# The coupling network's first layer from three partial products, with the mean and the residual added by transfers

**Trace summary.** One profiled execution on the slowest core, in us unless ns is written; L12 is line 12 of the kernel. 1 busy time (PEld: TensorE's weight loads), 2 busy tenths in 40 slices (PEclk: granted clock), 3 DMA queues, 4 the chain that ended last, 5 costly groups with the idle time before them and its releaser, 6 DMA issues.

```text
span 812.3 us, 16571 instructions; the slowest of 8 cores (806.3 to 812.3 us)
## 1 busy us (share of the span) xinstructions
PE 719.4 (89%) x5932; PEld 573.7 (71%) x5932; DVE 656.2 (81%) x937; ACT 547.2 (67%) x1082; POOL 44.5 (5%) x83
## 2 busy tenths in 40 slices
PE   0579997699999999999999999999999999999840
PEld 0134335488888888888878888888888888888720
DVE  1696640578989898989898989898989898988765
ACT  0125212387878787878787979797979797979641
POOL 5000000000101010101010101010101010100000
PEclk9989998899999999999999999999999999999965
DMA  8999923002231323232312222222222232320111
GB/s 147 315 286 223 309 97 117 1 2 58 71 102 65 106 61 106 64 106 65 106 65 104 67 96 75 98 73 94 77 88 82 71 100 76 95 104 35 71 52 52
DMA packets 13278, 80.82 MB, mean 99 GB/s; under 512 B 2064, under 2 KB 2064, under 8 KB 4112
## 3 DMA queue, kind: packets, MB, share of 16 engines
q1 hardware_dynamic: 12480, 75.06, 28.4%
q0 software_dynamic: 720, 4.72, 4.0%
HBM read 67.68 MB, written 16.81 MB: 104 GB/s over the span
## 4 chain that ended last, share of the span: by engine, by line
PE 60%; ACT 22%; issue 9%; DVE 5%; DMA 3%; ACTq 1%; DVEq 0%; SPq 0%
PE pb L845 20%; PE pb L875 14%; PE pb L878 9%; PE pb L801 6%; PE pb L855 5%; ACT h L423 5%; ACT h L406 4%; ACT Gb L458 3%; DMA xr<-x_n 3%; ACT L406 2%; PE pb L821 2%; PE pb L833 2%; ACT Vs L416 1%; ACT L458 1%; ACT sret L450 1%
## 5 line engine op out<-in xcount | busy, mean ns | idle before, releaser
L845 PE MATMUL pb<-h,w2b 128*128 128x256 bf16 x1536 | 181.2, 277 | 19.7 <-ACT h L423 19.4
L845 PEld LDWEIGHTS pb<-h,w2b 128*128 128x128 bf16 x1536 | 150.5, 99 | 45.9 <-issue 27.1
L423 ACT ACTIVATE h<-pre,svec_s 128x256 bf16<-128x256 f32 x256 | 116.8, 526 | 49.3 <-DVE pre L663 45.6
L875 PE MATMUL pb<-svb,wtsb 128*128 128x256 bf16 x1024 | 134.1, 274 | 1.0
L821 PE MATMUL pb<-xnb,w1b 128*128 128x256 bf16 x1024 | 123.1, 272 | 0.0
L875 PEld LDWEIGHTS pb<-svb,wtsb 128*128 128x128 bf16 x1024 | 99.5, 98 | 17.4 <-issue 5.4
L821 PEld LDWEIGHTS pb<-xnb,w1b 128*128 128x128 bf16 x1024 | 98.9, 97 | 15.7 <-issue 2.1
L430 ACT ACTIVATE h<-pb,svec_s 128x256 bf16<-128x256 f32 x192 | 79.2, 479 | 36.9 <-PE pb L845 35.2
L878 PE MATMUL pb<-xnb,diag 128*128 128x256 bf16 x640 | 91.6, 273 | 0.0
L833 PE MATMUL pb<-xnb,w1b 128*128 128x256 bf16 x512 | 87.3, 272 | 0.0
L615 DVE TENSOR_TENSOR_SCAN scanb<-a_s,carry,xn 128x256 f32<-128x256 f32 x128 | 84.0, 733 | 0.1
(11 more groups left out here) (106 smaller groups left out, 969.8 us busy)
## 6 DMA issues: line engine op xcount, KB each, us to landing
xn<-x_t SPq DMA_DIRECT2D x16, 1024.0 KB, 6.6
xr<-x_t SPq DMA_DIRECT2D x16, 1024.0 KB, 11.6
y_t<-xr SPq DMA_DIRECT2D x16, 1024.0 KB, 3.9
xr<-x_n SPq DMA_DIRECT2D x7, 1024.0 KB, 20.7
sret<-w_ret_t SPq DMA_DIRECT2D x4, 1024.0 KB, 30.0
MR<-scr_stats SPq DMA_DIRECT2D x14, 256.0 KB, 8.3
Zb<-x_n SPq DMA_DIRECT2D x3, 1024.0 KB, 12.0
Gb<-x_n SPq DMA_DIRECT2D x3, 1024.0 KB, 5.8
```

Source lines behind the costliest of these rows:

```text
L423: act.activation(out=h1[0][:, 2 * j + m, :], in_=pre[:, n % 4, m, :], func=AF.Gelu, bias=svec[:, SV_B1 + 2 * j + m:SV_B1 + 2 * j + m + 1]) ...
L845: i = pe.matmul(out=bank[:, m * TT:(m + 1) * TT], lhsT=w2b[:, cc, e * P:(e + 1) * P], rhs=h1[c == 0][:, cc, :], start=(cc == 0), stop=(cc ...
L875: pe.matmul(out=o, lhsT=wtsb[:, c, e * P:(e + 1) * P], rhs=svb[:, c, :], start=(c == 0), stop=False)
```

**Old kernel.**

| what | value |
|---|---|
| time, median of 2 runs | 811.27 us (811.04 to 811.5) |
| time of the profiled execution | 813.88 us |
| its span on the slowest core | 812.3 us |
| spans of the eight cores | 806.3 to 812.3 us |
| TensorE matmuls busy | 719.4 us (89%) |
| VectorE busy | 656.2 us (81%) |
| ScalarE busy | 547.2 us (67%) |
| GpSimd busy | 44.5 us (5%) |
| two successive loads of `xn` issued (one tile of the loop) | 482.55 and 523.32 us |
| mean traffic | 99 GB/s |

**Reference program.**

```python
def _twist(x):
    o_r, o_i, p_r, p_i = jnp.split(x, 4, axis=-1)
    return jnp.concatenate([p_r, -p_i, -o_r, o_i], axis=-1)

xn = _layernorm(x)                                   # x: 8 x 4096 x 1024
# recurrent part, per channel over time
s = a * s + (1.0 - a) * xt                           # scan
y_ret = einsum('tbd,ed->tbe', S, W) + b
y_loc = depthwise_conv5(xn, conv_w) + conv_b
s = y_ret + y_loc
# coupling part
gf = _global_net(xn.mean(axis=1), ...)
out = xn
for _ in range(3):
    tf = sigmoid(gelu(gelu(gelu(out @ w1 + b1) @ w2 + b2) @ w3 + b3) @ w4 + b4)
    combined = 0.7 * gf + 0.3 * tf
    coupling = 0.1 + adaptive_range * (combined - 0.5) * 2.0
    out = out + coupling * _twist(out)
return x + s * silu(out)
```

**Patch.** Split the input by chunks as x = (a, b, c, d), two chunks each. A product Y is formed with `wy` = w1[0:4] + w1[4:8] over chunks 0, 1, 6, 7 of x. A shared product S is formed with w1 chunks 0, 1, 6, 7 over `xsum` = x[0:4] + x[4:8]. ScalarE copies S out of its bank (`snap`), and TensorE goes on accumulating in the same bank with rewritten w1 chunks 2 to 5, which gives U. VectorE forms V = S - Y (`v_part`). The weight sums are made once in the prologue. In each tile `u_net` and `v_net` had 128 matmuls, and the three products have 96. The chains of cycle 1 of tile k+1 now stand ahead of those of cycle 3 of tile k.

For tiles 2 and on, the negated mean is copied into `xn` by a transfer from `MR` (`mean_spread`, SyncE), x is added to it by an accumulating transfer that GpSimd issues (`add_x`), and VectorE only multiplies. The output tile is s * silu in `xr`, onto which GpSimd's accumulating transfer adds x (`add_residual`), and then SyncE stores it; the last tile still adds on VectorE. `Gb` becomes `Ss`, `gw1b` is laid over a `sret` buffer and is loaded once all of `w_ret_t` is scaled, and `kt` also serves as `al3` and `be3`.

```diff
-        place(("l2", k, 2, 0), 0)
-        place(("l2", k, 2, 1), 1)
         if k + 1 < NT:
-            place(("l2", k + 1, 0, 0), 2)
-            place(("l2", k + 1, 0, 1), 3)
-        place(("l3", k, 2), 4)
+            place(("l2", k + 1, 0, 0), 0)
+            place(("l2", k + 1, 0, 1), 2)
+        place(("l2", k, 2, 0), 1)
+        place(("l2", k, 2, 1), 3)
         if k + 1 < NT:
-            place(("l3", k + 1, 0), 5)
-        place(("l4", k, 2), 6)
+            place(("l3", k + 1, 0), 4)
+        place(("l3", k, 2), 5)
         if k + 1 < NT:
-            place(("l4", k + 1, 0), 7)
+            place(("l4", k + 1, 0), 6)
+        place(("l4", k, 2), 7)
...
-        w1n = sb("w1n", [P, 4, D], BF16)
+        wy = sb("wy", [P, 4, D], BF16)
...
+        def shared(k):
+            return pre[:].rearrange("p a b t -> p (a b) t") if k == 0 else ct(Ss)
...
+            def mean_spread(k):
+                sync.wait_ge(s_mr, 16 * (k - 1))
+                sync.dma_start(out=ct(xn[k % 3]), in_=MR[:, 0:TT].unsqueeze(1).broadcast_to([P, NCH, TT])
+                               ).then_inc(s_nm[k % 3], 16)
...
+            mr_load(2)
             for k in range(NT + 1):
                 if k + 2 < NT:
                     if k == 0:
                         sync.wait_ge(s_z, 15)
                     else:
                         sync.wait_ge(s_out3, k)
-                    x_load(k + 2)
-                    mr_load(k + 2)
-                if k < NT:
-                    if k < 2:
-                        sync.wait_ge(s_z, NT)
-                    else:
-                        sync.wait_ge(s_out[k % 2], 16 * (k // 2))
-                    sync.dma_start(out=xr[k % 2][:], in_=xt[k]).then_inc(s_xr[k % 2], 16)
-                if k >= 1:
-                    sync.wait_ge(s_fin, k)
+                    mean_spread(k + 2)
+                if k + 3 < NT:
+                    mr_load(k + 3)
+                if k == NT - 1:
+                    sync.wait_ge(s_out3, NT - 2)
+                    sync.dma_start(out=xn[(NT - 2) % 3 - 1][:], in_=xt[NT - 1]).then_inc(s_xl, 16)
+                if k == NT:
+                    sync.wait_ge(s_fin, NT)
+                elif k >= 1:
+                    sync.wait_ge(s_xa[(k - 1) % 2], 16 * ((k - 1) // 2 + 1))
+                if k >= 1:
                     sync.dma_start(out=yt[k - 1], in_=xr[(k - 1) % 2][:]).then_inc(s_out[(k - 1) % 2], 16)
...
+            def add_x(k):
+                pool.wait_ge(s_nm[k % 3], 16 * ((k - 2) // 3 + 1))
+                pool.dma_start(out=xn[k % 3][:], in_=xt[k], accum_op=ALU.add).then_inc(s_xc[k % 3], 16)
+            def add_residual(k):
+                pool.wait_ge(s_fin, k + 1)
+                pool.dma_start(out=xr[k % 2][:], in_=xt[k], accum_op=ALU.add).then_inc(s_xa[k % 2], 16)
...
+            for k in range(NT):
+                if k + 2 < NT:
+                    add_x(k + 2)
+                if k + 1 < NT:
+                    halo(k + 1)
+                if k >= 1:
+                    add_residual(k - 1)
...
-            def keep_uv(k, j):
+            def snap(k, j):
+                act.wait_ge(s_sh, 4 * k + j + 1)
+                if k >= 2:
+                    act.wait_ge(s_uv, 4 * (k - 1) + j + 1)
+                bank = pb[slot[("u", k, j)][0]]
+                act.activation(out=shared(k)[:, 2 * j:2 * j + 2, :], in_=bank[:].rearrange("p (c t) -> p c t", c=2),
+                               func=AF.Copy).then_inc(s_snap, 1)
+            def keep_u(k, j):
                 bank = filled(("u", k, j))
                 if k >= 1:
-                    act.wait_ge(s_pre, 8 * (k - 1) + 4 + j + 1)
+                    act.wait_ge(s_pm, 8 * (k - 1) + 4 + j + 1)
                 act.activation(out=Us[:, 2 * j:2 * j + 2, :], in_=bank[:].rearrange("p (c t) -> p c t", c=2),
                                func=AF.Copy).then_inc(s_ku, 1)
-                bank = filled(("v", k, j))
-                act.activation(out=Vs[:, 2 * j:2 * j + 2, :], in_=bank[:].rearrange("p (c t) -> p c t", c=2),
-                               func=AF.Copy).then_inc(s_uv, 1)
...
-                act.activation(out=Gb[:], in_=Zb[:], func=AF.Silu).then_inc(s_tg, 1)
+                act.activation(out=Zb[:], in_=Zb[:], func=AF.Silu).then_inc(s_tg, 1)
...
+                if k + 1 < NT:
+                    for j in range(3):
+                        snap(k + 1, j)
+                    gelu_u(k + 1, 0)
+                    snap(k + 1, 3)
+                    gelu_u(k + 1, 1)
                 for j in range(4):
-                    if k + 1 < NT:
-                        gelu_u(k + 1, j)
                     gelu_pre(k, 2, j)
                     if k + 1 < NT:
-                        keep_uv(k + 1, j)
+                        keep_u(k + 1, j)
+                        if j < 2:
+                            gelu_u(k + 1, j + 2)
                 if k + 1 < NT:
+                    gelu2(k + 1, 0, 0)
+                    gelu2(k + 1, 0, 1)
                     cast_scan(k + 1)
                 gelu2(k, 2, 0)
                 gelu2(k, 2, 1)
                 if k + 1 < NT:
-                    gelu2(k + 1, 0, 0)
-                    gelu2(k + 1, 0, 1)
+                    gelu3(k + 1, 0)
                 gelu3(k, 2)
                 if k + 1 < NT:
-                    gelu3(k + 1, 0)
+                    tanh_k(k + 1, 0)
...
                 else:
-                    dve.wait_ge(s_mr, 16 * (k - 1))
-                    mr4 = MR[:].rearrange("p (b s q) -> p b s q", b=2, s=2)
-                dve.wait_ge(s_x[k % 3], 16 * (k // 3 + 1))
-                dve.tensor_sub(out=x4, in0=x4,
-                               in1=mr4[:, :, 0, :].unsqueeze(1).broadcast_to([P, NCH, 2, P])).then_inc(s_ln1, 1)
-                dve.wait_ge(s_ln1, k + 1)
-                dve.tensor_mul(out=x4, in0=x4,
-                               in1=mr4[:, :, 1, :].unsqueeze(1).broadcast_to([P, NCH, 2, P])).then_inc(s_xn, 1)
+                    dve.wait_ge(s_xc[k % 3], 16 * ((k - 2) // 3 + 1))
+                    dve.tensor_mul(out=ct(xn[k % 3]), in0=ct(xn[k % 3]),
+                                   in1=MR[:, TT:2 * TT].unsqueeze(1).broadcast_to([P, NCH, TT])).then_inc(s_xn, 1)
...
+            def pair_sum(k):
+                dve.wait_ge(s_cast, k + 1)
+                if k >= 1:
+                    dve.wait_ge(s_sh, 4 * k)
+                x = xnb[k % 2]
+                dve.tensor_add(out=xsum[:], in0=x[:, 0:4, 2:TT + 2], in1=x[:, 4:8, 2:TT + 2]).then_inc(s_xs, 1)
+            def v_part(k, j):
+                b, before, _ = slot[("v", k, j)]
+                if k >= 1:
+                    dve.wait_ge(s_pre, 8 * (k - 1) + 4 + j + 1)
+                dve.wait_ge(s_snap, 4 * k + j + 1)
+                dve.wait_ge(s_full[b], before + 1)
+                dve.tensor_sub(out=Vs[:, 2 * j:2 * j + 2, :], in0=shared(k)[:, 2 * j:2 * j + 2, :],
+                               in1=pb[b][:].rearrange("p (c t) -> p c t", c=2)).then_inc(s_uv, 1)
...
-                dve.tensor_mul(out=Gb[:], in0=Gb[:], in1=sv_[k % 2][:]).then_inc(s_f2, 1)
-                dve.wait_ge(s_f2, k + 1)
-                dve.wait_ge(s_xr[k % 2], 16 * (k // 2 + 1))
-                dve.tensor_add(out=xr[k % 2][:], in0=Gb[:], in1=xr[k % 2][:]).then_inc(s_fin, 1)
+                if k >= 2:
+                    dve.wait_ge(s_out[k % 2], 16 * (k // 2))
+                if k + 1 < NT:
+                    dve.tensor_mul(out=xr[k % 2][:], in0=Zb[:], in1=sv_[k % 2][:]).then_inc(s_fin, 1)
+                else:
+                    dve.tensor_mul(out=Zb[:], in0=Zb[:], in1=sv_[k % 2][:]).then_inc(s_f2, 1)
+                    dve.wait_ge(s_f2, 1)
+                    dve.wait_ge(s_xl, 16)
+                    dve.tensor_add(out=xr[k % 2][:], in0=Zb[:], in1=xn[(NT - 2) % 3 - 1][:]).then_inc(s_fin, 1)
...
-            dve.tensor_scalar(out=w1n[:], in0=w1b[:, 2:6, :], scalar1=-1.0, scalar2=None,
-                              op0=ALU.mult).then_inc(s_w1n, 1)
+            dve.tensor_add(out=wy[:], in0=w1b[:, 0:4, :], in1=w1b[:, 4:8, :]).then_inc(s_wy, 1)
+            dve.wait_ge(s_wy, 1)
+            dve.tensor_sub(out=w1b[:, 4:6, :], in0=w1b[:, 4:6, :], in1=w1b[:, 0:2, :])
+            dve.tensor_sub(out=w1b[:, 2:4, :], in0=w1b[:, 2:4, :], in1=w1b[:, 6:8, :]).then_inc(s_wx, 1)
+            pair_sum(0)
...
+                if k + 1 < NT:
+                    pair_sum(k + 1)
                 cycle2(k)
                 if k + 1 < NT:
+                    for j in range(4):
+                        v_part(k + 1, j)
...
-            def u_net(k, j):
-                bank, full = empty(("u", k, j))
-                x = xnb[k % 2]
+            def product(bank, j, parts, first=True, whole_bank=False):
                 for m in (0, 1):
                     e = slice((2 * j + m) * P, (2 * j + m + 1) * P)
-                    for cc in range(NCH):
-                        i = pe.matmul(out=bank[:, m * TT:(m + 1) * TT], lhsT=w1b[:, cc, e],
```

(157 more changed lines are left out.)

9 lines of the change are left out of this document (1 added, 8 removed).

**Predicted.** TensorE looked like the loop's bound, with ScalarE also pacing a tile's second half. A net 0.8 us a tile over 15 tiles gave 12 us, the prologue about nothing: 799 us, between 777 and 818.

**Outcome.** New time over old: 1.0142, so slower.

The changed kernel takes 823.47 us (median of 7 runs, 822.87 to 823.85) against 812.08 us for the kernel before in the same comparison (median of 6 runs, of which 5 took 811.04 to 813.51). The ratio is 1.0142 with a 95% interval of 1.0128 to 1.0155: slower by 1.4%. In some executions of either kernel some cores show a lower granted clock and the time is longer, as in the sixth of those runs at 917.68 us; ratios leave such executions out. The profiled executions took 823.48 and 813.88 us.

A forecast was written before the change was run, and what follows sets the result against it.

The forecast's parts named there:

- the way to a slower kernel that it called the strongest: Loop: accumulating transfer several us slower than a plain one, normalisation 4 us late, tile 42.3 us, whole about 832 us.
- The step on the new order in the loop: Loop: cycle 1's GELUs come earlier, layer 2 of tile k+1 overlaps ScalarE's cycle 3 and starts 1.5 us earlier.
- The term of 0.8 us a tile: Loop: next attention 1.0 us earlier, less 0.2 us charged for transfers; over 15 tiles 12 us.
- The prologue: Before the loop: 3.5 us of matmuls gained, about as much paid in weight sums.
- The transfers: Loop: mean's transfer and accumulating one in series, about 19 to 20 us with hand-over; just fits, 0.2 us charged.
- its own gap: Loop: time for both transfers, from the rotation's end at 482.5 to the normalisation at about 501.
- VectorE's new pair sum: Loop: an added sum of about 1 us on VectorE, gating TensorE little since VectorE was waiting there.

**Why the prediction was wrong.**

The forecast was 799 us, in a range of 777 to 818. Measured were 823.47 us, outside it and on the other side of the kernel before. That this is still within 2% of the kernel before, to which the prediction gave 0.43, is luck: it comes from two losses that are not in its sum. The range was also too narrow for its own text: the way to a slower kernel that it called the strongest, at 832 us, lay outside it.

**The main cause.** Two losses were missed, and the larger is in the loop: TensorE, with 32 matmuls less a tile, now pauses 0.7 and 1.6 us at layer 2 of the next tile, and after these pauses it gets half the clock for a while in 10 of 14 tiles. With the second pause filled with 14 needless matmuls a tile the kernel took 807.74 us, 15.7 us less; with ScalarE's GELUs reordered so that the pause shrinks, 807.96 us. The second loss is the prologue, where the loop begins 8.65 us later: with VectorE's order there altered the kernel took 818.16 us, 5.3 us less. The 15.7 us and the 8.65 us are nearly all of the 24.5 us between forecast and result. Against the kernel before, the clock ate what the loop gained (40.94 us a tile against 40.88), and the late prologue made the kernel slower. With both orders altered in one kernel, the cores with a mean granted clock of at least 0.96 averaged 796.4 us, against 808.0 for the kernel before on the same chip.

**The step on the new order in the loop failed.** It said that the GELUs of cycle 1 come earlier, so that layer 2 of the next tile runs while ScalarE finishes cycle 3. Layer 2 needs all eight GELUs of U, and the change put the last four of them behind GELUs of cycle 3 and copies of U. The last GELU of U ended at 505.10 us, and TensorE had finished its three products at 501.9. The prediction said that ScalarE paces this half together with TensorE, but did not ask which of ScalarE's results TensorE would wait for first.

**The clock was left out of the sum.** The kernel before ran its loop at a granted clock of 1.00. The prediction has no term for the clock, so it took that as given for a TensorE with less to do. A granted clock of 0.80 over the 8.1 us of layer 2 cost 8.07 - 6.49 = 1.6 us in such a tile, more than the 1.0 us which a tile gained where the clock held. The Trainium skill, "TensorE: Matmul & The Clock Gate", section "What's actually happening", says that the throttled state is the default and that activity releases it. This trace agrees as far as it goes: in the 2 us behind the pauses the granted clock was 0.50, and 4 us behind them, with TensorE busy all the time, it was 1.00 again.

**The term of 0.8 us a tile was about right, where the clock held.** It was 1.0 us, an estimate that was put and not worked out, less 0.2 us for the transfers. Tiles took 40.88 us before and 39.86 us where the clock held, in the changed kernel as well as in both runs that kept the clock up (the pause filled, the GELUs reordered). Of the 3.5 us of matmuls removed, the rest was not gained: with ScalarE's GELUs reordered, ScalarE waited only 0.8 us in this second part of a tile, which took 22.6 us, 0.24 us of it for the scan, which stands behind the V subtractions in VectorE's queue.

**The prologue was mis-sized.** The prediction set 3.5 us of saved matmuls against about as much of weight sums, so that nothing was left. But the products of tile 0 were not what gated there. It was VectorE's queue, since TensorE's row sums wait for VectorE's statistics. Weight and pair sums cost 4.1 us more than the old negation, one subtraction waited 3.99 us for a copy, and the three subtractions took 1.8 us, all ahead of the next statistics, which began 9.3 us later. Even with VectorE's order altered TensorE paused 3.06 us and then took 6.53 us, at a granted clock of 0.55, for a row sum of 3.59 us.

**The transfers were mis-sized the other way.** The prediction had the mean's copy and the accumulating transfer in series at 19 to 20 us and called that just fitting, though its own gap, from 482.5 to about 501, is 18.5 us. It made their lateness the strongest way to a slower kernel. In a tile of the changed kernel they took 15.1 us: 5.5 from the issue of the mean's copy to the issue of the accumulating transfer, and 9.6 to its landing, 4.2 us before the normalisation. With plain loads and the two passes of 2.29 us back on VectorE the kernel took 844.12 us, 20.65 us more. So this half of the change gains. About 1.0 us a tile of that gain is there where the clock held, and the rest is further falls of the clock without the transfers. The kernel did end slower, but by another way than the named one.

**VectorE's new pair sum was sized too high.** The prediction took about 1 us, and it took 0.69 us. The Trainium skill, "VectorE: DVE Perf Modes", section "The perf-mode tier table", gives a two-source bf16 operation of 2048 elements 1224 ns and an fp32 one 2293 ns; the trace agrees with 1.22 and 2.29 us.

**What to carry to other kernels.**

Taking work from the busiest engine is worth what the next engine's order lets through: look which result it waits for first once it is early, and put the producers of that result first in the other queues. When TensorE runs gapless at full clock, as it did here, look at the granted clock behind each pause that a change opens, and charge the matmuls there as well; filling the pause with needless matmuls is a cheap test of that. And one-time preparation costs its full length, and the waits in it, when it stands in the queue that gates the prologue.

**What was unexpected of the hardware.**

The granted clock fell after a stretch in which TensorE paused 0.7 and 1.6 us with 1.0 us of matmuls between, and not after each such stretch: the pauses were alike in all tiles, and 10 of 14 tiles were long. With one pause of 0.7 us left, the other filled, or with 0.84 and 0.41 us, no tile of the loop was long. With plain loads in place of the new transfers it also fell behind pauses of 0.39 and 1.47 us ahead of the attention, to 0.60 over 4.3 us.

An accumulating transfer of 1 MB landed after 8.8 to 9.4 us (medians), against 6.6 us for the plain load of `xn` and 11.6 us for that of the residual, of the same size, in the kernel before. A copy of 1 MB from a row that it reads eight times over, within SBUF, landed after 5.0 us. Issuing the accumulating one held GpSimd for 0.87 us.
